# An expert stage that runs two experts of eight: tokens scattered by expert into DRAM rows and gathered again

**Profile.** The page is one execution under the profiler, slowest core; times in us unless marked ns, Lnnn a source line. Parts: engine busy times, 40 slices in busy tenths (PEclk is TensorE's granted clock), DMA queues, the critical chain, the costliest instruction groups (busy, mean ns, idle before and its releaser), DMA issues.

```text
span 1070.8 us, 21388 instructions
## 1 busy us (share of the span) xinstructions
PE 966.1 (90%) x7492; PEld 804.1 (75%) x7492; DVE 709.1 (66%) x1438; ACT 453.2 (42%) x1365; POOL 395.5 (37%) x446
## 2 busy tenths in 40 slices
PE   3999999999999999996877999998689999977996
PEld 3888888888888888875766978796566666655885
DVE  5577675758585858564998343423348887887985
ACT  2634353434343434353531434443445555543553
POOL 3066464645464645433942434441001000101331
PEclk9899999999999999998987999996689999998998
DMA  9220000000000000001120000000000000000000
GB/s 378 66 114 2 1 1 0 0 0 0 0 0 0 0 0 0 0 1 53 31 54 1 1 1 0 0 0 0 1 2 2 1 0 0 0 2 0 21 20 40
DMA packets 5385, 21.14 MB, mean 20 GB/s; under 512 B 1849, under 2 KB 2113, under 8 KB 4385
## 3 DMA queue, kind: packets, MB, share of 16 engines
q1 hardware_dynamic: 4224, 18.51, 4.6%
q0 software_dynamic: 544, 1.44, 0.5%
q10 hardware_dynamic: 576, 0.66, 0.2%
HBM read 18.51 MB, written 2.10 MB: 19 GB/s over the span
## 4 chain that ended last, share of the span: by engine, by line
PE 53%; issue 18%; DVE 16%; POOL 5%; ACT 5%; DMA 1%; DVEq 0%; ACTq 0%; POOLq 0%
PE ps L453 7%; PE ps L455 5%; PE ps L454 5%; PE ps L588 5%; POOL hT_lo L1772 4%; PE ps L523 4%; PE ps L540 3%; PE ps L569 2%; PE ps L752 2%; PE ps L766 2%; DVE arena L1263 2%; PE ps L554 2%; PE ps L880 1%; DVE arena L1500 1%; PE ps L907 1%
## 5 line engine op out<-in xcount | busy, mean ns | idle before, releaser
L1691 POOL TENSOR_TENSOR arena<-arena 96x256 f32<-96x256 f32 x256 | 209.0, 836 | 215.6 <-DVE arena L1263 215.4
L948 ACT ACTIVATE arena<-ps,arena 128x128 f32<-128x128 f32 x256 | 90.6, 365 | 198.3 <-DVE arena L1273 186.7
L1262 DVE TENSOR_TENSOR arena<-ps,rope_c 96x512 f32<-96x512 f32 x128 | 87.8, 686 | 129.7 <-PE ps L455 129.5
L453 PE MATMUL ps<-xn_lo,wc_hi 128*96 (+1 forms) x512 | 154.1, 301 | 1.0 <-ACTq L316 0.9
L924 ACT ACTIVATE arena<-ps 128x256 f32<-128x256 f32 (+2 forms) x260 | 109.9, 480 | 101.8 <-PE ps L554 44.7
L455 PE MATMUL ps<-xn_hi,wc_hi 128*96 (+1 forms) x512 | 143.5, 280 | 0.0
L454 PE MATMUL ps<-xn_hi,wc_lo 128*96 (+1 forms) x512 | 143.1, 279 | 0.0
L1772 POOL TENSOR_TENSOR hT_lo<-arena,hT_hi 128x512 fp32r<-128x512 f32 x64 | 83.8, 1332 | 111.1 <-ACT hT_hi L1059 111.0
L1117 ACT ACTIVATE late<-ps,arena 128x128 f32<-128x128 f32 x256 | 73.2, 369 | 89.1 <-DVE arena L1489 89.1
L453 PEld LDWEIGHTS ps<-xn_lo,wc_hi 128*96 128x96 f32 x512 | 82.3, 161 | 29.0 <-issue 18.5
L1389 DVE SCALAR_TENSOR_TENSOR x<-ps,arena,x 128x256 f32 (+1 forms) x128 | 53.0, 475 | 73.1 <-PE ps L455 73.0
(11 more groups left out here) (206 smaller groups left out, 2242.9 us busy)
## 6 DMA issues: line engine op xcount, KB each, us to landing
arena<-in_L_ffn_fc_w SPq DMA_DIRECT2D x2, 2048.0 KB, 9.9
x<-in_x SPq DMA_DIRECT2D x2, 1024.0 KB, 7.6
arena<-in_L_xattn_Wq SPq DMA_DIRECT2D x2, 1024.0 KB, 12.6
arena<-in_L_xattn_Wo SPq DMA_DIRECT2D x1, 2048.0 KB, 22.9
out_x<-x SPq DMA_DIRECT2D x4, 512.0 KB, 2.6
arena<-in_L_xattn_w_kc_q SPq DMA_DIRECT2D x2, 768.0 KB, 14.1
arena<-in_L_xattn_W_qr SPq DMA_DIRECT2D x1, 768.0 KB, 17.1
arena<-in_L_ffn_w_down SPq DMA_DIRECT2D x1, 704.0 KB, 4.2
```

Of the source, the lines that this page charges most:

```text
L453: mm(o, w_hi, m_lo, start=start, stop=False)
L948: last = nc.scalar.activation(prob[:, p % 4, k, :], bank(SB + k // 2)[:, (k % 2) * P:(k % 2 + 1) * P], ACT.Exp, bias=nmax[:, p % 2, k:k + ...
L1262: V.tensor_tensor(t1[:, h, :], q, rc, ALU.mult)
L1691: last = G.tensor_tensor(roped[:, p % 2, h, lo:lo + GT], t1[:, h, lo:lo + GT], t2[:, h, other:other + GT], ALU.add)
```

**Old kernel.**

- time, median of 3 runs: 1071.51 us
- time of the profiled execution: 1072.61 us
- its span in the profile: 1070.8 us
- TensorE (PE) busy: 966.1 us, 90%
- VectorE (DVE) busy: 709.1 us, 66%
- ScalarE (ACT) busy: 453.2 us, 42%
- GpSimd (POOL) busy: 395.5 us, 37%
- chain that ended last: PE 53%, issue 18%, DVE 16%, POOL 5%, ACT 5%

**Task.**

```python
probs = softmax(x @ gate_w)                              # 8 experts
gate_score, gate_idx = top_k(probs, 2)
gate_score = gate_score / sum(gate_score)
combine = einsum('tk,tke->te', gate_score, onehot) * alpha
h = einsum('th,ehi->eti', x, fc1_w) + fc1_b              # 256 -> 256
h = gelu(h)
y = einsum('eti,eih->eth', h, fc2_w) + fc2_b             # 256 -> 256
out = einsum('eth,te->th', y, combine)
```

**Change tried.** Ranking, layernorm output and placement move into the first attention, group by group. For each token and each of its two experts, the normalised row and its combine weight (264 floats in all) are scattered to a DRAM buffer `rows`, in which each expert has a region of 2,048 rows; the buffer is zeroed first with four DMAs (18.4 MB). After the last group a list of 40 tiles of 128 rows is worked out (first row and expert of each), and the stage runs through the tiles: load, transpose, split, first product with a bias row, Gelu, transpose, split, second product, scale by the combine weight, store back to `rows`. In the second attention GpSimd gathers each token's two result rows and adds them to x, and layernorm, transposes and split follow there, a half-group ahead; projections and all that follows come eight steps later (`PJ3`). The barrier between the first attention and the expert stage is gone.

```diff
+TILES = TOPK * TOKENS // P + NE          # 40
+ROW = D + 8
-        STEPS2, BIAS_AT, LN_AT = NE + 2, NE, NE + 1
+        ROUTED, EXP_AT, TAKEN_AT, COUNT_AT, PLACE_AT = 18, 1, 1, 2, 3
+        SCATTER_AT = (4, 5)
+        U2, H2, D2 = 1, 2, 3
+        STEPS2 = TILES + D2
-        S3, T3, O3, R3, U3, Y3 = 4, 6, 8, 9, 10, 11
+        PJ3 = HALF3                      # 8
+        S3, T3, O3, R3, U3, Y3 = PJ3 + 4, PJ3 + 6, PJ3 + 8, PJ3 + 9, PJ3 + 10, PJ3 + 11
...
 SyncE
+            for q in range(ZERO_DMAS):
+                sp.dma_start(flat[:, n, :], zeros.unsqueeze(1).to_broadcast([P, n.stop - n.start, ZERO]))\
+                    .then_inc(zeroed, 16)
...
+            sp.wait_ge(tiles_set, 2)
+            sp.wait_ge(scattered, 16 * TOPK * GB * NG)
+            for j in range(TILES + XBUF):
+                if j >= XBUF:
+                    n = j - XBUF
+                    sp.wait_ge(y_out, n + 1)
+                    sp.dma_start(rows[bass.ds(begins[n], P), 0:D], yt[:, n % YBUF, :]).then_inc(st_y[n % YBUF], 16)
+                if j < TILES:
...
+                    sp.dma_start(xt[:, j % XBUF, :], rows[bass.ds(begins[j], P), :]).then_inc(ld_t[j % XBUF], 16)
...
 TensorE
+            def linear(o, rows_hi, rows_lo, w_hi, w_lo, which, e):
+                mm(o, ones_row[:], bias[:, which, bass.ds(e, 1), :].rearrange("r a d -> r (a d)"), start=True, stop=False)
+                for c in range(DC):
+                    hi, lo = (w[:, bass.ds(e, 1), c, :].rearrange("p a d -> p (a d)") for w in (w_hi, w_lo))
+                    last = mm3(o, rows_hi[:, c, :], rows_lo[:, c, :], hi, lo, False, c == DC - 1)
+                return last
...
+            for t in range(STEPS2):
+                turn_rows(t)
+                up(t - U2)
+                turn_hidden(t - H2)
+                down(t - D2)
...
 ScalarE
+            for t in range(STEPS2):
+                tile_x_hi(t)
+                tile_gelu(t - U2)
+                tile_h_hi(t - H2)
+                tile_out(t - D2)
...
 VectorE
+                if part == 1:
+                    dve.wait_ge(gate_exp, grp + 1)
+                    V.tensor_tensor(above, other, mine, ALU.is_gt)
+                    link(V.tensor_tensor(tied, other, mine, ALU.is_equal), 2)
+                    link(V.tensor_tensor(tied, tied, before.unsqueeze(1).to_broadcast(pairs), ALU.mult), 3)
+                    link(V.tensor_tensor(above, above, tied, ALU.add), 4)
+                    link(V.tensor_reduce(rank, above, AX.X, ALU.add), 5)
+                    link(V.tensor_scalar(taken, rank, TOPK - 0.5, None, ALU.is_lt), 6)
...
             def body(g, i):
...
+                if i <= PLACE_AT:
+                    route(g, i)
...
+            for t in range(STEPS2):
+                tile_x_lo(t)
+                tile_h_lo(t - H2)
+                quantise_at(t)
...
 GpSimd
+            def scatter(g, i):
+                s = stage(g, 0, NPAIR + 1, NPAIR)
+                if isinstance(g, int) and g == 1 and i == NPAIR - 1:
+                    pool.wait_ge(zeroed, 16 * ZERO_DMAS)
+                if s is None or i not in SCATTER_AT:
+                    return
+                n = SCATTER_AT.index(i)
+                held(placed, s[0] + 1)
+                for b in range(GB):
+                    k = n * GB + b
+                    G.indirect_dma_start(out=rows, out_offset=bass.IndirectOffsetOnAxis(
+                        ap=place[:, k:k + 1].bitcast(U32), axis=0), in_=xn2[:, n, b, :],
+                        in_offset=None).then_inc(scattered, 16)
...
+            def next_x(g, i):
...
+                if u <= 1:
+                    for b in range(GB):
+                        k = u * GB + b
+                        G.indirect_dma_start(out=yg[:, at, u, b, :], out_offset=None, in_=rows,
+                                             in_offset=bass.IndirectOffsetOnAxis(ap=place[:, k:k + 1].bitcast(U32),
+                                                                                 axis=0)).then_inc(ld_y, 16)
+                if u == 3:
+                    held(ld_y, 16 * TOPK * GB * (half + 1))
+                    G.tensor_tensor(xb, xb, yg[:, at, 0, :, 0:D], ALU.add).then_inc(y_half, 1)
+                    held(y_half, 2 * half + 2)
+                    G.tensor_tensor(xb, xb, yg[:, at, 1, :, 0:D], ALU.add).then_inc(x_sum, 1)
```

More of the change, by code:

```diff
@@ L170, in build @@
         fc2 = carve(raw, 4096, P, [NE, IC, D])
[L172 to L185, removed]
+        bias_rows = carve(raw, 8448, 2, [2, NE, D])
+        count = carve(raw, 12544, 1, [NE, NB])
+        full = carve(raw, 12672, 1, [NE])
+        earlier = carve(raw, 12680, 1, [NE, NE])
+        ends = carve(raw, 12744, 1, [NE])
+        number = carve(raw, 12752, 1, [P])
+        over = carve(raw, 12880, 1, [TILES, NE])
+        begin = carve(raw, 13200, 1, [TILES])
+        owner = carve(raw, 13240, 1, [TILES])
+        limit = carve(raw, 13408, 1, [NB])
         wkv1 = carve(raw, 0, DCTX, [2 * D])
@@ L327, in stage, with pipeline @@
             return g - back, (i - lag) % steps
[L329 to L332, removed]
+        def pipeline(eng, groups, steps, body, head=1, tail=1):
+            for g in range(head):
                 for i in range(steps):
                     body(g, i)
-            for i in range(steps):
-                body(groups, i)
+            with eng.Fori(head, groups) as g:
+                for i in range(steps):
+                    body(g, i)
+            for g in range(groups, groups + tail):
+                for i in range(steps):
+                    body(g, i)
         B_LAG, S_LAG, N_LAG, T_LAG, O_LAG = 1, 2, 3, 4, 5
         Y_AT, L_AT, G_AT = 5, 7, 7
-        STEPS2, BIAS_AT, LN_AT = NE + 2, NE, NE + 1
+        ROUTED, EXP_AT, TAKEN_AT, COUNT_AT, PLACE_AT = 18, 1, 1, 2, 3
+        SCATTER_AT = (4, 5)
+        SPLIT_AT, SPLIT_FIRST = 6, 5
+        U2, H2, D2 = 1, 2, 3
+        STEPS2 = TILES + D2
+        QUANT_AT = 4
         STEPS3, NG3 = 16, 4
-        S3, T3, O3, R3, U3, Y3 = 4, 6, 8, 9, 10, 11
+        HALF3 = STEPS3 // 2
+        PJ3 = HALF3
+        S3, T3, O3, R3, U3, Y3 = PJ3 + 4, PJ3 + 6, PJ3 + 8, PJ3 + 9, PJ3 + 10, PJ3 + 11
         ROWS3 = 2
@@ new lines, in _ @@
+            sp.wait_ge(bias_set, 2)
+            for part, (b1, b2) in enumerate(((fc1b_hi, fc2b_hi), (fc1b, fc2b))):
+                with nc.allow_non_contiguous_dma("the rows of a small bias"):
+                    sp.dma_start(rows_b[part, 0].rearrange("(e c p) -> p e c", e=NE, c=IC), b1).then_inc(bias_stored, 16)
+                sp.dma_start(rows_b[part, 1].rearrange("(e d) -> e d", e=NE), b2).then_inc(bias_stored, 16)
+            sp.wait_ge(q_mm, 2 * NPAIR * NG)
+            sp.dma_start(fc2_late[:], a["L0_ffn_fc2_w"][:, NE // 2:NE]).then_inc(ld_f2, 16)
@@ L615, in body, with turn_rows @@
                 to_rank(g, i)
+                places(g, i)
                 close_group(g, i, True)
-            pipeline(pe, NG, NPAIR, body)
+            pipeline(pe, NG, NPAIR, body, head=2)
+            for i in range(NPAIR):
+                places(NG + 1, i)
+            pe.wait_ge(routed, ROUTED * NG)
+            mm(bank(6)[0:1, 0:NE], onesb[:, 0:1], total[:, 0, :])
+            mm(bank(6)[0:1, P:2 * P], onesb[:, 0:1], strict).then_inc(p_mm, 1)
+            experts = []
+            def turn_rows(j):
+                if j >= TILES:
+                    return
+                pe.wait_ge(ld_t[j % XBUF], 16 * (j // XBUF + 1))
+                wait(pe, xT_lo_out, j - 1)
+                for c in range(DC):
+                    last = nc.tensor.transpose(bank(j % 2)[:, c * P:(c + 1) * P], xt[:, j % XBUF, c * P:(c + 1) * P],
+                                               ident[:])
+                last.then_inc(xt_mm, 1)
@@ new lines, in linear, with up @@
+            def linear(o, rows_hi, rows_lo, w_hi, w_lo, which, e):
+                mm(o, ones_row[:], bias[:, which, bass.ds(e, 1), :].rearrange("r a d -> r (a d)"), start=True, stop=False)
+                for c in range(DC):
+                    hi, lo = (w[:, bass.ds(e, 1), c, :].rearrange("p a d -> p (a d)") for w in (w_hi, w_lo))
+                    last = mm3(o, rows_hi[:, c, :], rows_lo[:, c, :], hi, lo, False, c == DC - 1)
+                return last
+            def up(j):
+                if j < 0 or j >= TILES:
+                    return
+                if j == 0:
+                    pe.wait_ge(fc_lo1, NE)
+                    pe.wait_ge(bias_set, 3)
+                if j % 4 == 0:
+                    _, four = nc.values_load_multi_w_load_instructions(
+                        tiles_i[0:1, 1, j:j + 4], engines=(mybir.EngineType.PE,), min_val=0, max_val=NE - 1)
+                    experts.extend(four)
+                pe.wait_ge(xT_lo_out, j + 1)
+                wait(pe, u_gelu, j - 1)
+                linear(bank(2 + j % 2)[:, 0:INTER], xT_hi[:, j % 2], xT_lo[:, j % 2], fc1_hi, fc1_lo, 0,
+                       experts[j]).then_inc(u_mm, 1)
```

(160 more changed lines are left out.)

596 lines of the change are left out of this document (297 added, 299 removed).

**Outcome.** Run time went down by 0.73%.

The changed kernel takes 1066.8 us (median of 20 runs, 1059.6 to 1076.4), beside 1074.2 us of the kernel before over 20 runs: a ratio of 0.9927, with a 95% interval of 0.9901 to 0.9953. It is faster by 0.7%, where 76 us, 7%, had been forecast. The ratio compares fast runs alone; three of the changed kernel's 20 runs fell into a slower state.

A forecast was written before the change was run, and what follows sets the result against it. TensorE was taken to set the expert stage's time; a gain of 131 us less 55 us coming back gave 76 us net, so 995 us, 8 times in 10 between 955 and 1,040.

The forecast's parts named there:

- The expert stage: Expert stage and value products: routed tiles at 2.6 us each, 111 us plus 10.6, against 236 + 17 us; gain 131 us.
- a later start of the projections: Second attention: projecting starts eight steps later, about 18 us given back, partly filled with turning weights.
- The strongest rival: Expert tiles: eight hand-offs leave TensorE waiting, 4.6 us a step; with routing losses about 1,100 us; slower by over 1%: 0.07.
- The second attention: Second attention: the layernorm and split that move into it cost about 10 us.
- The first attention: First attention: VectorE's routing and GpSimd's scatters stall the busy TensorE somewhat, 12 us over eight groups.
- The first tile: Before the first tile: last group's routing on VectorE, four GpSimd scatters and the first load delay it by about 15 us.

**Why the prediction was wrong.**

**The main cause.** The routed stage gained what was forecast, and nearly all of it was given back around it: 109.2 us gained, 105.4 us lost, in four separate places. The largest is a hand-off without slack in the second attention, 36 us: giving it two steps of slack took the stage from 257.0 to 218.7 us (220.6 us before the change) and the kernel to 1031.2 us, 0.9619 of the time before. The prediction sized the costs by busy time and by chains of operations, 37 us in all outside the expert stage (15, 12 and 10 us); most of the loss is waiting that the order of the work makes: TensorE idles 70 us more than before.

- **The expert stage (forecast: 131 us gained, 18 of which returned by a later start of the projections, 113 net).** Right. First expert product to first projection took 253.4 us before and 144.2 us after, 109.2 us less. A tile took 2.8 us for the 2.6 counted, and TensorE's clock didn't fall in the stage (0.93 in both kernels). The strongest rival, that the hand-offs of a tile stretch a step to 4.6 us, did not come about.
- **The second attention (forecast: 10 us for the layernorm and split that move there).** Wrong step, and the largest: 36.4 us. The forecast took the moved work to be the price. VectorE is busy for 16 us more in the stage than before (173.8 for 157.1 us), but the kernel with two more steps of lag carries the same work (173.5 us) and has no loss there at all. The price came from the layout: the split of a half-group ends in the very step before the projection that reads it, so TensorE waited for it eight times, 26.4 us in all, and ran the projections at a median of 415 ns a matmul instead of 281.
- **The start of the first attention (forecast: nothing).** Missed. The first rotary product came 11.1 us later (62.26 for 51.12 us), because set-up ahead of it reads an 8 KB bias queued behind 3 MB of expert weights, none of which is read before 526 us. Issued ahead of them, it landed in 1.5 instead of 9.1 us, and the start came back by 8.8 us.
- **The first attention (forecast: 12 us, for VectorE's ranking and GpSimd's scatters).** Right in what it blamed, mis-sized by half: it lost 23.4 us. TensorE idled for 1.8 us of this stretch before and for 20.7 us after (440.0 less 419.3 us busy), 12.9 us of it in waits for the layernorm and 6.6 us in twelve waits for ScalarE, and it was busy 4.5 us longer, at a granted clock of 0.98 instead of 1.00. The twelve waits come from the ranking: they are gone in a kernel that leaves out the ranking and the weights worked out with it. That kernel's first attention still took 437.3 us, since TensorE was busy 3.8 us longer at a clock of 0.97. About half of the waits for the layernorm come from the order of the scatters: each layernorm waited for scatters out of its own buffer, half of which GpSimd had issued only after that layernorm's own statistics. With the scatters moved ahead of the reciprocal square root of the next layernorm these waits fell to 6.1 us and the stretch to 429.3 us. Whether the 6.1 us left are due to the layernorm that is written twice or to the scatters as such was not tried apart.
- **The first tile (forecast: 15 us of delay).** Mis-sized by half: last query to first expert product grew from 31.1 to 64.3 us, by 33.2. VectorE's operations are in the chain as forecast, but not at the durations they have elsewhere. Four layernorm writes and one operation on 40 numbers took 10.2 us while GpSimd split weights beside them, and 1.6 us in a kernel that holds GpSimd back, where the stretch was 6.9 us shorter than without the hold. With the scatters moved ahead, and no hold, it was 2.9 us shorter than in the changed kernel. The chain also holds work that the forecast left out: 2.3 us of bias copies and 3.6 us for six splits of the first weights.

With the lag, the loads, the scatters and GpSimd's hold put right the kernel takes 1006.8 us, close to the 995 us forecast: most of the forecast's gain was there to be had, but not in the kernel as it was written.

**What to carry to other kernels.**

When work moves from one stage to another, count not only its busy time but the steps between its end and its first reader: a software pipeline with none stalls its bottleneck engine each round, and here one constant was worth 38 us. A saving in one stage is to be read with its neighbours, stretch by stretch between fixed marks, since the total alone showed 0.7%. A stretch that keeps its length when a suspect is left out doesn't clear the suspect: here its waits were gone and a lower clock hid them. Look as well at what each new transfer stands behind in its queue, and at what a reused buffer waits for.

**What the runs showed of the hardware.**

GpSimd's elementwise work can stop a VectorE operation altogether, even a very small one. One operation of 1 x 40 numbers took 4.36 us, up to the end of three GpSimd splits, and 0.17 us without them. A layernorm write of 128 x 256 took 4.82 us, up to the end of GpSimd's splits, and 0.40 us without them; in another kernel four such writes took 1.29 to 1.35 us each beside splits of 1.25 to 1.31 us. It goes both ways: GpSimd's three splits took 3.70 us in one kernel and 9.15 us in the one where they met VectorE's copies and splits. The Trainium skill, page "SBUF — State Buffer", section "Who interferes with whom", says that VectorE in its two-port modes and GpSimd share one pair of ports, that the pair is locked for a whole instruction, and that the loser is blocked and not merely slowed. The traces agree, with these numbers, though they don't show which mode an operation ran in. They show one thing more: the operation on 40 numbers stayed blocked over three GpSimd instructions in a row and the first layernorm write over four, while the four writes of the other kernel got their turn after each. By the trace the operation on 40 numbers began 0.6 us before the first of its three splits; what held it until then isn't shown.
